# A graph layer's adjacency product on eight cores: item pieces on a second DMA queue, and h products behind a group's second unit

## The chip, the cores and the metric

The kernel runs on all 8 cores of one Trainium2 chip. Each core computes 1250 of the 10000 output rows by itself; the cores exchange nothing. The time is the device time of the slowest core in microseconds. Each execution gives one time; of the kernel before three are shown (185.29, 185.61 and 186.32, median 185.61).

## The reference

```python
def _L0_gnn_ref(user_feat, item_feat, adj, W_item, b_item, W_user, b_user):
    h = item_feat @ W_item.T + b_item
    b = user_feat @ W_user.T + b_user
    return jax.nn.relu(adj @ h + b)
x = _layernorm(x + _L0_gnn_ref(x, L0_gnn_item_feat, adj, ...), axis=-1)
```

x and item_feat are 10000 x 128 and adj is 10000 x 10000, all float32. adj @ h is nearly all of the work: 100 million adjacency words, of which each core reads 12.5 million (50 MB).

## The kernel before

**Tiling.** A core holds the transposed product: acc[s] is 128 features x up to 498 of its rows, in three ranges (498, 496 and 256 rows), each in a bank of PSUM for the whole run. The 10000 items are the contraction. They are cut into 79 blocks of up to 128, and the blocks into 21 groups: group 0 is the short block of 16 items, group 1 has two blocks, groups 2 to 20 have four each. The last four groups (17 to 20) are the tail, the first 17 the body.

**Units.** A unit is the piece of adjacency that one step works on. In the body it is one block by all 1250 rows (units 0 to 62: unit 0 is group 0, units 1 and 2 group 1, and so on in fours; group 13 is units 47 to 50, group 14 units 51 to 54, group 15 units 55 to 58, group 16 units 59 to 62). In the tail it is two blocks by one range of rows, all tail groups for the first range, then for the second, then for the third (units 63 to 86), so that a range is finished, normalised and stored while the next is still being summed.

**Splitting.** fp32 precision is kept by two parts. For each unit ScalarE (ACT) copies the raw words to adj_hi in fp32r (`split`, L521), VectorE (DVE) subtracts to get adj_lo (`rest`, L606), and TensorE (PE) sums three products, adj_hi with h_lo, adj_hi with h_hi, adj_lo with h_hi (`sum_unit`, L444): nine matmuls for a body unit. adj_hi and adj_lo are rings of 7500 words, six body units: a split waits until PE has used the unit six before.

**h.** For each group PE multiplies the item pieces by W_item (`h_of`, L423) into one of two PSUM banks, DVE adds the bias (`h_add`, L590), ACT makes h_hi (`h_split`, L510), and DVE h_lo (`h_rest`, L598). h_hi and h_lo have five slots, so h of a group can be made up to four groups ahead. `H_IN` (L199) says which h groups are made in which body group c: [2], [3], [4, 5], [6, 7], then c + 4. In group c PE runs `h_of` ahead of the group's first unit; DVE adds after its first rest and takes h_lo at the group's end; ACT makes h_hi at the group's end.

**Transfers.** SyncE (SP) issues nearly all loads, in one hand-written order (L339 to L377). The adjacency comes in 66 chunks (`load_chunk`, L361), mostly of 2048 words a partition (1 MB); chunks 31 to 35 have 2250 words (1125 KB), chunks 36 to 41 1250 words (625 KB), and those of the tail 996, 992 and 512 words. They go to `raw`, a buffer of 20000 words a partition that is filled in laps; a chunk waits until DVE has taken the rest of the last unit whose words it overwrites (`lo_ready`). Chunk 31 brings unit 48 and most of unit 49; chunk 32 the rest of 49, unit 50 and a part of 51; chunk 33 the rest of 51, unit 52 and a part of 53; chunk 34 the rest of 53, unit 54 and a part of 55. The item features come in 12 pieces (`load_items`, L349): pieces 0, 1, 2 are groups 0 and 1, group 2, group 3; piece i from 3 on is groups 2i - 2 and 2i - 1 (512 KB), and piece 11 is group 20 alone (256 KB). They go to three slots in turn, so that piece i waits until PE has made the h products of piece i - 3 (`h_product`). ScalarE's queue loads `item_side` (W_item and the bias) and piece 0 at the start, and stores one small block at the end. SP issues the others in the chunks' order: piece i stands just behind the first chunk of the body group in which its first h group is made, which puts pieces 3 to 11 behind chunks 3, 6, 8, 13, 18, 23, 28, 33 and 38.

Of the kernel before, what the change touches and what calls it, by code (L numbers as in the profile page):

```python
# [28 lines left out]
P = 128  # L29
# [161 lines left out]
ITEM_SLOTS = 3  # L191
# [5 lines left out]

H_FIRST = 2
H_IN = [[2], [3], [4, 5], [6, 7]] + [[c + TAIL_GROUPS] for c in range(4, BODY)]  # L199
assert [g for gs in H_IN for g in gs] == list(range(H_FIRST, len(GROUPS)))  # L200


# [43 lines left out]
def build(nc, adj_t, item_t, item_consts, user_consts, out):  # L246
    ctx = ExitStack()
    with ctx:
# [89 lines left out]
        @block.sync  # L338
        def _(sp):  # L339
            def load_items(i):  # L340


                if i >= ITEM_SLOTS:
                    first, n = ITEM_PIECES[i - ITEM_SLOTS]
                    sp.wait_ge(h_product, first + n)
                first, n = ITEM_PIECES[i]
                words = sum(group_words(g) for g in range(first, first + n))
                at = P * sum(group_words(g) for g in range(first))
                sp.dma_start(items[:, i % ITEM_SLOTS, 0:words],  # L349
                             item_t[at:at + P * words].rearrange("(p w) -> p w", p=P)  # L350
                             ).then_inc(item_loaded[i % ITEM_SLOTS], 16)

            def load_chunk(c):
                chunk = CHUNKS[c]


                before = max(RAW_BEFORE[c], FIRST_UNIT_OF_CHUNK[c - LOADS] if c >= LOADS else -1)
                if before >= 0:
                    sp.wait_ge(lo_ready, before + 1)
                src = adj_t[chunk.dram:chunk.dram + chunk.parts * chunk.pitch].rearrange("(p w) -> p w", p=chunk.parts)  # L360
                sp.dma_start(raw[0:chunk.parts, chunk.at:chunk.at + chunk.words], src[:, 0:chunk.words]  # L361
                             ).then_inc(raw_loaded[c % LOADS], 16)


            load_chunk(1)
            load_chunk(0)
            load_items(1)
            loaded = 2
            for c in range(2, len(CHUNKS)):


                while loaded < len(ITEM_PIECES) and stage_of_piece(loaded) <= GROUP_OF_CHUNK[c - 1]:
                    load_items(loaded)
                    loaded += 1
                if GROUP_OF_CHUNK[c] == X_GROUP and GROUP_OF_CHUNK[c - 1] < X_GROUP:
                    sp.dma_start(user_side[:, :], user_consts).then_inc(user_side_loaded, 16)
                load_chunk(c)  # L377

            first, rows = RANGES[0]
            sp.wait_ge(o_ready, 1)  # L380
            sp.dma_start(out[first:first + 3 * P, :].rearrange("(q p) d -> p q d", p=P), o[:, 0, 0:3, :]
                         ).then_inc(out_stored, 16)
            sp.dma_start(out[first + 3 * P:first + rows, :], o[0:rows % P, 0, 3, :]).then_inc(out_stored, 16)

            first, rows = RANGES[1]
            sp.wait_ge(o_ready, 4)
            sp.dma_start(out[first:first + 3 * P, :].rearrange("(q p) d -> p q d", p=P), o[:, 1, 0:3, :]
                         ).then_inc(out_stored, 16)

            first, rows = RANGES[LAST]  # L390
            sp.wait_ge(last_o_ready, len(row_blocks(LAST)))
            sp.dma_start(out[first:first + rows, :].rearrange("(q p) d -> p q d", p=P), o[:, LAST, 0:rows // P, :]
                         ).then_inc(out_stored, 16)
            sp.wait_ge(out_stored, 16 * (2 * LAST + 1))
# [13 lines left out]
        def _(pe):  # L408
# [75 lines left out]
            for g in range(H_FIRST):  # L484
                h_of(g)
            for c in range(BODY):
                for g in H_IN[c]:
                    h_of(g)
                for u in GROUP_UNITS[c]:
                    sum_unit(u)  # L490
                if c == X_GROUP:
                    x_term()
            for u in TAIL_UNITS:
# [6 lines left out]
        @block.scalar  # L500
        def _(act):
            def h_split(g):

                _, blocks, parts = GROUPS[g]

                act.wait_ge(h_sum_ready, g + 1)

                if g >= H_SLOTS:
                    act.wait_ge(unit_used, GROUP_UNITS[g - H_SLOTS][-1] + 1)
                nc.scalar.copy(h_hi[0:parts, g % H_SLOTS, 0:blocks, :], h_sum[0:parts, g % H_SUM_SLOTS, 0:blocks, :]  # L510
                               ).then_inc(h_hi_ready, 1)

            def split(u):

                for c in CHUNKS_OF_UNIT[u]:
                    if FIRST_UNIT_OF_CHUNK[c] == u:
                        act.wait_ge(raw_loaded[c % LOADS], 16 * (c // LOADS + 1))

                if SPLIT_BEFORE[u] >= 0:
                    act.wait_ge(unit_used, SPLIT_BEFORE[u] + 1)  # L520
                nc.scalar.copy(split_of(adj_hi, u), raw_of(UNITS[u])).then_inc(hi_ready, 1)  # L521

            def spread_first():

                act.wait_ge(y_centred, 1)
                for q, n in row_blocks(0):
                    last = nc.scalar.activation(squares[0:n, q // P, :], ps_y[0][0:n, q // P, :], ACT.Square,
                                                accum_out=sum_sq[0:n, q // P:q // P + 1])
                last.then_inc(sum_sq_ready, 1)
                act.wait_ge(sum_sq_ready, 1)  # L530
                for q0, q1, n in row_parts(0):
                    last = nc.scalar.activation(std[0:n, 0, q0:q1], sum_sq[0:n, q0:q1], ACT.Sqrt,
                                                bias=eps_col[0:n, 0:1], scale=1.0 / D)
                last.then_inc(std_ready, 1)

            def deviation(s):

                blocks = len(row_blocks(s))
                act.wait_ge(moments_ready, 4 * (s - 1) + blocks)
                nc.scalar.activation(std[:, s, 0:blocks], moments[:, s, 0:blocks, 1], ACT.Sqrt,  # L540
                                     bias=eps_col[:, 0:1], scale=1.0).then_inc(std_ready, 1)

            def scale_rows(s, ks):

                act.wait_ge(shift_ready, s)
                for k in ks:
                    n = row_blocks(s)[k][1]
                    nc.scalar.activation(o[0:n, s, k, :], turned(s, k, n), ACT.Identity,  # L548
                                         bias=shift[0:n, s, k:k + 1], scale=rstd[0:n, s, k:k + 1]).then_inc(o_ready, 1)

            act.dma_start(item_side[:, :], item_consts).then_inc(item_side_loaded, 16)  # L551
            words = sum(group_words(g) for g in range(ITEM_PIECES[0][1]))
            act.dma_start(items[:, 0, 0:words], item_t[0:P * words].rearrange("(p w) -> p w", p=P)
                          ).then_inc(item_loaded[0], 16)
            act.wait_ge(eps_ready, 1)
            nc.scalar.activation(std[:, 0, 0:1], eps_col[:, 0:1], ACT.Sqrt)  # L556
            for g in range(H_FIRST):
                h_split(g)
            for c in range(BODY):
                for n, u in enumerate(GROUP_UNITS[c]):  # L560
                    split(u)
                    if n == 0:
                        for g in H_IN[c][:-1]:
                            h_split(g)
                h_split(H_IN[c][-1])
            for u in TAIL_UNITS:
                split(u)
                if u == LAST_UNIT[0] + NORM_END:
                    spread_first()
            deviation(1)  # L570
            scale_rows(1, [0, 1])
            deviation(LAST)
            scale_rows(1, [2, 3])


            act.wait_ge(o_ready, 5)
            first, rows = RANGES[1]
            act.dma_start(out[first + 3 * P:first + rows, :], o[0:rows % P, 1, 3, :]).then_inc(out_stored, 16)

        @block.vector  # L580
        def _(dve):
# [94 lines left out]
            for c in range(BODY):  # L676
                for n, u in enumerate(GROUP_UNITS[c]):
                    rest(u)
                    if n == 0:
                        for g in H_IN[c][:-1]:  # L680
                            h_add(g)
                            h_rest(g)
                        h_add(H_IN[c][-1])
                h_rest(H_IN[c][-1])
                if c == X_GROUP:

                    dve.wait_ge(consts_ready, 1)
# [2 lines left out]
                                            ).then_inc(w_res_ready, 1)  # L690
            for u in TAIL_UNITS:
                rest(u)
                for s in range(len(RANGES) - 1):
                    if u == min(LAST_UNIT[s] + SUM_END[s], LAST_UNIT[s + 1]):
                        residual(s)
# [57 lines left out]
```

## Time and profile before

| | |
|---|---|
| median of three executions | 185.61 us (185.29 to 186.32) |
| the profiled execution's own time | 184.45 us |
| its longest span, core 1 (first to last instruction) | 182.4 us; all cores 181.6 to 182.4 |
| PE, DVE, ACT busy, core 1 | 167.7, 142.8, 111.6 us |
| moved by DMA, core 1 | 56.75 MB, mean 311 GB/s |
| granted TensorE clock, mean of the span | 0.973 to 0.995 of full |

The profile is of one execution. Its times are microseconds from the first instruction of the core's span; the execution's own time is 2.05 us more than the longest span. Busy time of PE is modelled from pipelined matmuls and isn't PE at its peak. SPq and ACTq are the parts of SyncE and ScalarE that issue DMAs. The slices are 40 equal parts of the span, 4.56 us each.

### The profile page before, as it was taken

Reading aid. Unit: us, or ns where it says so; the run is one execution under the profiler, and the core shown is the slowest. Engines: PE = TensorE matmul, PEld = TensorE weight load, DVE = VectorE, ACT = ScalarE, POOL = GpSimd, SP = SyncE. Lnnn points to the kernel's source line nnn. Section 1 sums busy time; section 2 is a strip of 40 time slices with the busy share of each in tenths; the row PEclk is TensorE's granted clock in tenths of the full one; section 3 lists DMA queues with packets and bytes.
Section 4 is the critical chain, followed back from the end, with each engine's and each line's share of the span. In section 5 each row is a group of like instructions: output and inputs, shape, how many; then the busy total and the mean of one; then the engine's idle time right before and its main releaser. Section 6 shows DMA issues by size and latency. Waiting matters only on the chain.

```text
span 182.4 us, 2401 instructions; the slowest of 8 cores (181.6 to 182.4 us)
## 1 busy us (share of the span) xinstructions
PE 167.7 (92%) x894; PEld 141.1 (77%) x894; DVE 142.8 (78%) x158; ACT 111.6 (61%) x126; POOL 1.1 (1%) x8
## 2 busy tenths in 40 slices
PE   5388999999999999999989999979999999999980
PEld 1277979797788888898868886868788888887970
DVE  0168697978597989788779886786997997789983
ACT  3047392838484767477375936392986766779813
POOL 2000000000000000000000000000000000000000
PEclk9996999999999999999999999999999999999996
DMA  5999999999999999999999999999999999999503
GB/s 180 285 297 346 325 349 331 345 340 341 341 345 340 340 367 328 320 314 323 355 349 335 346 345 317 342 341 328 321 341 343 336 299 330 318 361 341 157 0 84
DMA packets 12739, 56.75 MB, mean 311 GB/s; under 512 B 1350, under 2 KB 2856, under 8 KB 8888
## 3 DMA queue, kind: packets, MB, share of 16 engines
q1 hardware_dynamic: 12312, 56.27, 92.6%
q10 hardware_dynamic: 416, 0.33, 0.7%
q8 instruction: 7, 0.11, 0.2%
q14 instruction: 4, 0.03, 0.0%
HBM read 55.96 MB, written 0.64 MB: 310 GB/s over the span
## 4 chain that ended last, share of the span: by engine, by line
DMA 47%; PE 43%; DVE 4%; ACT 3%; issue 1%; ACTq 0%; SPq 0%; DVEq 0%
DMA raw<-adj_t 43%; PE acc L444 37%; PE ps_h L423 4%; DMA items<-item_t 3%; ACT adj_hi L521 3%; DVE adj_lo L606 2%; PE acc L456 1%; DVE h_sum L590 1%; PE ps_y L465 0%; ACT o L548 0%; DVE y L615 0%; PE ps_y L476 0%; DVE o L663 0%; ACTq L551 0%; ACT h_hi L510 0%
## 5 line engine op out<-in xcount | busy, mean ns | idle before, releaser
L521 ACT CAST adj_hi<-raw 128x1250 fp32r<-128x1250 f32 (+4 forms) x87 | 97.1, 1141 | 46.1 <-DMA raw<-adj_t 45.9
L606 DVE TENSOR_TENSOR adj_lo<-raw,adj_hi 128x1250 fp32r<-128x1250 f32 (+4 forms) x87 | 113.4, 1336 | 15.2 <-ACT adj_hi L521 15.1
L444 PE MATMUL acc<-adj_hi,h_lo 128*128 128x496 f32 (+3 forms) x237 | 62.0, 365 | 4.1 <-ACT adj_hi L521 4.0
L444 PE MATMUL acc<-adj_lo,h_hi 128*128 128x496 f32 (+3 forms) x237 | 60.9, 360 | 0.3
L444 PE MATMUL acc<-adj_hi,h_hi 128*128 128x496 f32 (+3 forms) x237 | 59.8, 355 | 0.0
L444 PEld LDWEIGHTS acc<-adj_hi,h_lo 128*128 128x128 f32 (+1 forms) x237 | 40.0, 192 | 11.6 <-issue 5.1
L444 PEld LDWEIGHTS acc<-adj_lo,h_hi 128*128 128x128 f32 (+1 forms) x237 | 40.0, 191 | 8.9 <-DVE adj_lo L606 3.4
L444 PEld LDWEIGHTS acc<-adj_hi,h_hi 128*128 128x128 f32 (+1 forms) x237 | 40.2, 191 | 6.0
L590 DVE TENSOR_TENSOR h_sum<-ps_h,item_side 128x512 f32<-128x512 f32 (+2 forms) x21 | 13.8, 657 | 16.0 <-PE ps_h L423 15.9
L423 PE MATMUL ps_h<-item_side,items 128*128 128x128 f32 (+1 forms) x158 | 22.2, 289 | 4.0 <-DMA items<-item_t 4.0
L423 PEld LDWEIGHTS ps_h<-item_side,items 128*128 128x128 f32 (+1 forms) x158 | 20.3, 201 | 6.1 <-issue 5.5
L510 ACT CAST h_hi<-h_sum 128x512 fp32r<-128x512 f32 (+2 forms) x21 | 12.4, 592 | 16.0 <-DVE h_sum L590 16.0
L598 DVE TENSOR_TENSOR h_lo<-h_sum,h_hi 128x512 fp32r<-128x512 f32 (+2 forms) x21 | 13.8, 655 | 2.9 <-ACT h_hi L510 2.9
L481 PE MATMUL ps_y<-warm 128*128 128x512 bf16 x5 | 2.3, 626 | 1.2 <-DVE warm L668 1.2
L615 DVE SCALAR_TENSOR_TENSOR y<-acc,user_side 128x128 f32<-128x128 f32 (+2 forms) x4 | 2.1, 540 | 1.1 <-PE acc L444 1.1
L548 ACT ACTIVATE o<-ps_y,shift,rstd 128x128 f32<-128x128 f32 (+1 forms) x4 | 1.6, 457 | 1.3 <-DVE shift L656 1.3
L556 ACT ACT_TABLE_LOAD x1 | 1.3, 1283 | 1.7 <-PEq L746 1.7
L456 PE MATMUL acc<-user_side,w_user_res 128*128 128x498 f32 (+2 forms) x6 | 2.3, 513 | 0.0
L540 ACT ACTIVATE std<-moments,eps_col 128x4 f32<-128x4 f32 (+1 forms) x2 | 0.6, 296 | 2.7 <-DVE moments L643 2.7
L481 PEld LDWEIGHTS ps_y<-warm 128*128 128x128 bf16 x5 | 0.6, 133 | 2.1 <-DVE warm L668 1.2
L456 PEld LDWEIGHTS acc<-user_side,w_user_res 128*128 128x128 f32 x6 | 1.1, 190 | 0.9 <-issue 0.9
L476 PE MATMUL ps_y<-ident,y 128*128 128x128 f32 (+1 forms) x5 | 0.9, 277 | 0.5 <-DVE y L615 0.5
(30 smaller groups left out, 12.2 us busy)
## 6 DMA issues: line engine op xcount, KB each, us to landing
raw<-adj_t SPq DMA_DIRECT2D x25, 1024.0 KB, 25.7
raw<-adj_t SPq DMA_DIRECT2D x5, 1125.0 KB, 28.6
items<-item_t SPq DMA_DIRECT2D x8, 512.0 KB, 25.5
raw<-adj_t SPq DMA_DIRECT2D x8, 498.0 KB, 19.3
raw<-adj_t SPq DMA_DIRECT2D x8, 496.0 KB, 18.6
raw<-adj_t SPq DMA_DIRECT2D x6, 625.0 KB, 27.6
raw<-adj_t SPq DMA_DIRECT2D x8, 256.0 KB, 14.1
raw<-adj_t SPq DMA_DIRECT2D x2, 784.0 KB, 28.5
```

What stands on the lines that cost most here:

```text
L423: last = nc.tensor.matmul(ps_h[g % 2][0:parts, b, :], items[:, i % ITEM_SLOTS, at:at + parts], w_item_t, start=True, stop=True)
L444: last = nc.tensor.matmul(acc[s][:, 0:rows], weights[0:unit.parts, h_slot, unit.b0 + b, :], moving[0:unit.parts, at:at + rows], start=not ...
L456: nc.tensor.matmul(acc[s][:, 0:rows], w_user_res[:, :], x_t[:, first:first + rows], start=False, stop=False)
L481: nc.tensor.matmul(ps_y[0][:, :, :], warm[:, 0:P], warm[:, :], start=True, stop=True)
L510: nc.scalar.copy(h_hi[0:parts, g % H_SLOTS, 0:blocks, :], h_sum[0:parts, g % H_SUM_SLOTS, 0:blocks, :]).then_inc(h_hi_ready, 1)
L521: nc.scalar.copy(split_of(adj_hi, u), raw_of(UNITS[u])).then_inc(hi_ready, 1)
L548: nc.scalar.activation(o[0:n, s, k, :], turned(s, k, n), ACT.Identity, bias=shift[0:n, s, k:k + 1], scale=rstd[0:n, s, k:k + 1]).then_inc( ...
L556: nc.scalar.activation(std[:, 0, 0:1], eps_col[:, 0:1], ACT.Sqrt)
L590: nc.vector.tensor_tensor(h_sum[0:parts, g % H_SUM_SLOTS, 0:blocks, :], ps_h[g % 2][0:parts, 0:blocks, :], bias, ALU.add).then_inc(h_sum_r ...
L598: nc.vector.tensor_tensor(h_lo[0:parts, g % H_SLOTS, 0:blocks, :], h_sum[0:parts, g % H_SUM_SLOTS, 0:blocks, :], h_hi[0:parts, g % H_SLOTS ...
L606: nc.vector.tensor_tensor(split_of(adj_lo, u), raw_of(UNITS[u]), split_of(adj_hi, u).bitcast(FP32), ALU.subtract).then_inc(lo_ready, 1)
L615: nc.vector.scalar_tensor_tensor(out=y[:, first + q:first + q + n], in0=acc[s][:, q:q + n], scalar=b_user_col, in1=x_t[:, first + q:first ...
```

## The change

SP keeps item pieces 1 and 2 and loses pieces 3 to 11, with their waits for h products. ACT issues those on its own DMA queue, each behind the first split of the body group before the one in which its first h group is made (piece 10 behind unit 47, piece 11 behind unit 55), after the same wait on `h_product`. Piece 3 comes behind unit 1, piece 4 behind unit 3, piece 5 behind unit 7.

In group c PE now runs `h_of` behind the group's second unit (behind the first in group 0, which has one). DVE's `h_add` comes at the end of the group, and ACT's `h_split` and DVE's `h_rest` of it follow the second unit of the next group; those of the last body group follow the first tail unit. The matmuls and the elementwise work are the same in number and size, and so are all bytes.

```diff
+SP_ITEM_PIECES = 2
+H_UNIT = [min(1, GROUPS[c][1] - 1) for c in range(BODY)]
...
             def load_items(i):
-                if i >= ITEM_SLOTS:
-                    first, n = ITEM_PIECES[i - ITEM_SLOTS]
-                    sp.wait_ge(h_product, first + n)
                 first, n = ITEM_PIECES[i]
...
             load_items(1)
-            loaded = 2
+            load_items(2)
             for c in range(2, len(CHUNKS)):
-                while loaded < len(ITEM_PIECES) and stage_of_piece(loaded) <= GROUP_OF_CHUNK[c - 1]:
-                    load_items(loaded)
-                    loaded += 1
...
             for c in range(BODY):
-                for g in H_IN[c]:
-                    h_of(g)
-                for u in GROUP_UNITS[c]:
+                for n, u in enumerate(GROUP_UNITS[c]):
                     sum_unit(u)
+                    if n == H_UNIT[c]:
+                        for g in H_IN[c]:
+                            h_of(g)
...
+            def load_items(i):
+                first, n = ITEM_PIECES[i - ITEM_SLOTS]
+                act.wait_ge(h_product, first + n)
+                first, n = ITEM_PIECES[i]
+                words = sum(group_words(g) for g in range(first, first + n))
+                at = P * sum(group_words(g) for g in range(first))
+                act.dma_start(items[:, i % ITEM_SLOTS, 0:words],
+                              item_t[at:at + P * words].rearrange("(p w) -> p w", p=P)
+                              ).then_inc(item_loaded[i % ITEM_SLOTS], 16)
...
+            loaded = SP_ITEM_PIECES + 1
...
                 for n, u in enumerate(GROUP_UNITS[c]):
                     split(u)
                     if n == 0:
-                        for g in H_IN[c][:-1]:
+                        while loaded < len(ITEM_PIECES) and stage_of_piece(loaded) <= c + 1:
+                            load_items(loaded)
+                            loaded += 1
+                    if n == H_UNIT[c] and c > 0:
+                        for g in H_IN[c - 1]:
                             h_split(g)
-                h_split(H_IN[c][-1])
             for u in TAIL_UNITS:
                 split(u)
+                if u == TAIL_UNITS[0]:
+                    for g in H_IN[BODY - 1]:
+                        h_split(g)
...
                     rest(u)
-                    if n == 0:
-                        for g in H_IN[c][:-1]:
-                            h_add(g)
+                    if n == H_UNIT[c] and c > 0:
+                        for g in H_IN[c - 1]:
                             h_rest(g)
-                        h_add(H_IN[c][-1])
-                h_rest(H_IN[c][-1])
+                for g in H_IN[c]:
+                    h_add(g)
...
                 rest(u)
+                if u == TAIL_UNITS[0]:
+                    for g in H_IN[BODY - 1]:
+                        h_rest(g)
```

## Rows read from the trace of the kernel before

**Rows 1.** Page, core 1: busy us (share of span) and instructions by engine.

```profile
PE 167.7 (92%) x894; PEld 141.1 (77%) x894; DVE 142.8 (78%) x158; ACT 111.6 (61%) x126; POOL 1.1 (1%) x8
```

**Rows 2.** Page: DMA tenths and GB/s in 40 slices; q10's packets, MB, share.

```profile
DMA  5999999999999999999999999999999999999503
GB/s 180 285 297 346 325 349 331 345 340 341 341 345 340 340 367 328 320 314 323 355 349 335 346 345 317 342 341 328 321 341 343 336 299 330 318 361 341 157 0 84
...
q10 hardware_dynamic: 416, 0.33, 0.7%
```

**Rows 3.** Waits, core 1: who waited for whom: us total, times, longest.

```profile
ACT adj_hi L521 <- DMA raw<-adj_t: 45.9, 42, 3.5
...
PE acc L444 <- ACT adj_hi L521: 4.0, 7, 1.0
...
SPq L361 <- DVE adj_lo L606: 96.8, 48, 5.6
...
SPq L349 <- PE ps_h L423: 6.3, 2, 5.8
```

**Rows 4.** Chain that ended last, core 1: start us, us, what.

```profile
49.63 0.89 PE ps_h L423 x8
50.53 6.86 PE acc L444 x36
...
98.77 28.06 DMA raw<-adj_t
```

**Rows 5.** The same chain of core 0.

```profile
90.19 28.25 DMA raw<-adj_t
...
176.81 0.61 DVE y L615 x2
```

**Rows 6.** Timeline, core 0: start us, us, engine, line, operation, count [idle before].

```profile
112.92 1.23 ACT L521 CAST adj_hi<-raw 128x1250 fp32r<-128x1250 f32 x1
...
119.83 0.81 PE L444 MATMUL acc<-adj_hi,h_lo 128*128 128x498 f32 x3 [0.62 <-ACT adj_hi L521]
...
121.72 2.37 ACT L521 CAST adj_hi<-raw 128x1250 fp32r<-128x1250 f32 x2 [0.37 <-DMA raw<-adj_t]
...
127.93 0.80 PE L444 MATMUL acc<-adj_hi,h_lo 128*128 128x498 f32 x3
```

**Rows 7.** Timeline, core 1, SyncE's queue: start us, us of issuing.

```profile
2.58 0.92 SPq L361 DMA_DIRECT2D raw<-adj_t  x2
9.27 0.33 SPq L349 DMA_DIRECT2D items<-item_t  x1
...
108.40 3.81 SPq L349 DMA_DIRECT2D items<-item_t  x1
...
122.77 6.71 SPq L361 DMA_DIRECT2D raw<-adj_t  x1
```

**Rows 8.** Windows, core 0: us, busy of each engine, PE clock, DMA share, GB/s.

```profile
4.00:8.00 4.00, 0.00 (x0) 0.00 (x0) 0.00 (x0) 0.00 (x0) 0.00 (x0) 1.00 0.94 233
8.00:14.00 6.00, 4.65 (x20) 3.73 (x20) 2.85 (x6) 1.83 (x3) 0.00 (x0) 1.00 1.03 305
```

**Rows 9.** DMA issues, core 1: count, KB each, median us from issue to landing.

```profile
items<-item_t SPq DMA_DIRECT2D x8, 512.0 KB, 25.5
...
items<-item_t ACTq DMA_DIRECT2D x1, 136.0 KB, 6.2
```

**Rows 10.** Issues by tile, core 1: duration ns min/median/max, first and last start.

```profile
L361 SPq DMA_DIRECT2D raw<-adj_t x66: 327/644/6714, 0.7 to 160.8; - x66
...
L553 ACTq DMA_DIRECT2D items<-item_t x1: 453/453/453, 1.2 to 1.2; - x1
```

**Rows 11.** Timeline, core 1: unit 53's matmuls, splits of 55 to 57, unit 56.

```profile
128.24 0.81 PE L444 MATMUL acc<-adj_hi,h_lo 128*128 128x498 f32 x3 [0.44 <-ACT adj_hi L521]
...
129.78 3.51 ACT L521 CAST adj_hi<-raw 128x1250 fp32r<-128x1250 f32 x3
...
134.65 0.73 PE L444 MATMUL acc<-adj_hi,h_lo 128*128 128x498 f32 x3
```

## The prediction

> **What bounds the kernel now.** I read the views from the whole to the place where the end is set. The page's busy table [rows 1] gives PE 92% of the span, DVE 78% and ACT 61%: PE looks like the bound. The slices of the span say otherwise: the 16 DMA engines are full from the second slice to the 37th, at about 340 GB/s [rows 2]. The waits name what each engine lacks: ACT waited 45.9 us in 42 pieces for adjacency chunks, and PE only 4.0 us in all for ACT's splits [rows 3]. So two paces lie close together. In the body PE does four units in 6.86 us and one group of h products in 0.89 us [rows 4], 7.75 us a group. A group's bytes are 2.56 MB of adjacency and 0.26 MB of items; at about 0.34 MB/us [rows 2] that is 8.3 us. The transfers are the slower ones, and PE lives on its lag until it meets them. Behind the body no item pieces are left, and PE falls behind the transfers.
>
> The end is thus the maximum, over all chunks, of "the chunk lands, plus one split, plus all PE work that is left". The chain shows which chunk it is. On core 0 chunk 32 (issued at 90.19) lands at 118.43, ACT splits unit 49, PE starts it at 119.83 after 0.62 us of idling [rows 5, 6], and from there PE is busy until the last residual at 176.81 [rows 5]. Core 1, the slowest by 0.1 us, hangs on chunk 34 (98.77 + 28.06 = 126.83 [rows 4]), and PE idles only 0.44 us ahead of its first unit [rows 11]. The other cores' chains have the same form, four of them with chunk 32. The profiled execution took 184.45 us, 2.05 more than the longest span, and 1.16 less than the median of the runs shown, 185.61; I take the sum on the profiled one and carry the difference over.
>
> **The change part by part.**
>
> **SP's waits for h products go.** They cost SP 6.3 us in two pieces, against 96.8 us for DVE [rows 3], all of it in the first 15 us: SP issues nothing between 3.5 and 9.27 us [rows 7]. Behind those its waits show none: in the body they were long fulfilled. With them gone, SP issues chunks 4 to 10 from 3.5 us on. That pays only if the DMA engines lacked work. On core 0 their share was 0.94 from 4 to 8 us and 1.03 from 8 to 14, so they were hardly idle, yet they moved 233 and 305 GB/s, against the 340 of later slices [rows 2, 8]. Under 340 that is 35 x 6 us = 210 KB, or 0.6 us, in the stretch where the queue ran low, and 107 x 4 us = 428 KB, or 1.3 us, before it; but before 8 us enough was queued, and the rows of those transfers are short. No row shows whether a fuller queue would lift the rate. Bounds 0 and 1.9 us; I take 0.4, nearer to the 0.6. It shifts every later landing forward, so it counts in full.
>
> **Nine item pieces move from SP's queue to ACT's.** Their bytes stay. What changes is who stands ahead of whom. Before, a piece stood in one queue with the chunks and landed 25.5 us after its issue, behind every chunk issued before it [rows 9]: piece 10 had its place between chunks 33 and 34. Now ACT issues piece 10 behind the split of unit 47, which ends at 114.15 on core 0 [rows 6], with chunk 32 still 4.3 us from landing, and nothing ahead of it on its own queue. If the two queues share the engines, its 0.52 MB go ahead of parts of chunks 31 to 33, and each later byte up to the piece's old place comes up to 0.52 / 0.34 = 1.54 us later. It depends on the share: with one row of the piece (4 KB) for each row of a chunk (9 KB) it gets a third, and chunk 32 slips by d with d = (4.3 + d) / 3, so 2.1, which is capped at 1.54; if 2 us of the landing time is not moving bytes, d = (2.3 + d) / 3 = 1.15. Bounds 0 (the piece yields to the chunks) and 1.54; I take 1.3.
>
> The Trainium skill (DMA: Bandwidth & Descriptors, section "Queues, rings and completion order") says that SP and ACT each own one ring on every DMA engine and that the engine takes turns between rings, packet by packet; by that rule the slip is near its cap, and its section "Issuing engines are not separate DMA queues" speaks against any gain in bandwidth. In this trace the second queue, q10, carried 0.33 MB in all [rows 2], so hardly any of it is seen here.
>
> On core 0 chunk 32 has no slack: the end moves by all of it. Chunk 33 slips too, by 1.54: it landed at 121.7 [rows 6]; with 1.54 of slip and 1.38 for the split and its handing over unit 51 could start at 124.6, and now h18 stands behind unit 52 rather than ahead of unit 51, so unit 53 starts at 124.6 + 3.43 + 0.89 = 128.9, against 127.93: 1.0 us, less than chunk 32's. Chunk 34 lands behind piece 10 in both kernels and doesn't slip. On core 1, where it was the last, chunk 32's slip passes PE's 0.44 us of idling there and leaves up to 0.9. So core 0 sets the term: +1.3 us. Earlier pieces slip the chunks before them in the same way, but a slip is lost at the end only if PE doesn't idle after it; its 4.0 us of idling lie in seven pieces [rows 3], the last of them behind these. Piece 11 is 0.26 MB, 0.77 us, and the units that it meets were split well ahead of PE (unit 56 on core 1 was ready at 132.2, its turn came at 134.65 [rows 11]): nothing.
>
> **ACT issues nine DMAs.** One issue took ACT 0.45 us, and SP 0.33 where it wasn't held up [rows 10]; nine are 4 us beside 45.9 us of waiting. Behind each issue the second unit's split is queued; and ACT waits for chunks in 42 places [rows 3]. Cost 0. Without that cover it would be 0.45 us once, on the last chunk to bind. Its waits for h products are fulfilled: piece 10 wants group 13, whose product PE made four groups earlier. But SP's own issues took up to 6.7 us late in the body, where its chunks are smaller and more of them in flight (the issue of piece 11 took 3.81) [rows 7, 10]; no row shows whether ACT's would share that. Bounds 0 and 6.7; I take 0, as its queue holds one piece at a time, and keep the rest as a rival.
>
> **h products behind a group's second unit.** PE does the same 21 groups, 0.89 us each, two of them (h19, h20) behind unit 53 as before. DVE's sum now ends the group, and ACT's and DVE's splits of it follow a unit pair later; an h group is used four groups on, 31 us, so that lag is free. At the start it is a gain: unit 1's split no longer stands behind h2, so PE can start it sooner by under 1 us. That is lost again wherever PE next waits for a chunk, as it does in seven places [rows 3]. So 0 either way. At the end of group 16 DVE waits for h20's product while two more units lie ready for PE, 3.4 us of work; DVE's sum and next rest take less: 0.
>
> **Sum:** +1.3 - 0.4 = +0.9; and as one of the two ends of the slip is much the nearer (1.54 against 0), while the other isn't excluded, I round to +0.8. 184.45 + 0.8 = 185.25, and 185.61 + 0.8 = **186.4 us**. The measurement can tell about 0.5%, 0.93 us, from no change.
>
> **The rivals.**
>
> Faster: **the early fill pays in full.** With seven more chunks queued from 4 us on the engines run at 340 GB/s from the start and gain 1.9 us; from a gain of 1.3 us on it outweighs the slip. For it: 233 and 305 GB/s in the first 14 us; against it: the shares of 0.94 and 1.03 there [rows 8]. 185.61 - 1.9 + 0.5 (a small slip) = 184.2.
>
> Nothing moves: **the piece yields.** ACT's queue gets what the chunks leave, or the slip ends before chunk 32's last bytes; d = 0.4 at most, the fill gives 0.4 back. 185.6. The change then does what it says and no wait on the path was removed.
>
> Slower: **ACT is held in its issues** as SP is. SP was held for 3.81 us in one issue and 6.71 in another, both behind 100 us [rows 7, 10]. Behind unit 55 ACT would be held from 131.0 on; unit 56's slack is 2.4 us [rows 11], so a hold decides from there on: 3.81 costs 1.4 us and 6.7 costs 4.3, on top of the forecast's 0.8. 188 to 191; I take 189. Earlier in the body SP's issues were mostly short (median 0.64 [rows 10]), which does no harm.
>
> Slower by far: **the piece queues behind all chunks** and lands 25.5 us after issue, where some 9.5 us are given (five units and an h group): 16 us of stall each, over 230 us. Against it: separate queues on the page, and the two first transfers on ACT's queue landed in 6.2 us or less [rows 9] though 640 KB went first on SP's.
>
> **How the numbers follow.** Forecast (+0.2 to +1.6, that is 185.8 to 187.2) 0.42; nothing moves 0.24; fill pays 0.15; ACT held 0.15; queued behind 0.04. Range 184.1 to 189.2: from the fill's end to ACT's, leaving out the extremes. Faster by over 0.5% (below 184.7): the fill, and a little of the others, 0.18. Within: all of "nothing moves" less that little, and the lower half of the forecast, 0.43. Slower: 0.39.
>
> **What would show it.** The GB/s between 8 and 14 us: the fill. The item pieces' time to landing on ACT's queue: some 5 to 8 us if they share, 25 if not. Chunk 32's landing on core 0, 1 us later against 118.43, and PE's idle time ahead of unit 49, from 0.62 to some 2: the slip. ACT's issue durations: 0.33 to 0.5 or several us. PE unbroken from about 121 us to the last residual. I am wrong if chunk 32 lands as early as before, or if something other than a landing starts PE's last unbroken stretch.

## The result, and the profile after

The changed kernel takes 186.42 us in the median of 20 executions, against 185.52 us of the kernel before in 20 beside them: the ratio is 1.0046, with a 95% interval of 1.0029 to 1.0062, or +0.85 us. In a later comparison on another chip (12 and 35 executions) it was 1.0018, interval 0.9990 to 1.0046. The time is that of the slowest of eight cores, and the slowest lies 1.1 to 1.6 us above the mean of the cores, by chance a different one each time. So the experiments below are read by a steadier number too: **the mean of the eight spans, averaged over the executions**. By it the changed kernel costs +0.61 +- 0.09 us on the second chip (184.96 against 184.35; +- is the standard error throughout). The three chips of the experiments differ by up to 1.9 us for the same kernel, so that every difference is taken on one chip.

One caution on the two profiles: that of before was of an execution 1.1 us under its median, that of after (187.57 us) of one 1.15 us over it. Their difference of 3.1 us isn't the change's.

The page's queues and the DMA issues of the changed kernel, core 3 (the slowest); columns as in [rows 2] and [rows 9]:

```profile
q10 hardware_dynamic: 1712, 4.78, 8.0%
...
raw<-adj_t SPq DMA_DIRECT2D x25, 1024.0 KB, 26.3
...
items<-item_t ACTq DMA_DIRECT2D x8, 512.0 KB, 9.9
```

The second queue now carries 4.78 MB instead of 0.33, and a piece lands 9.9 us after its issue, where it took 25.5 [rows 9]. A chunk issued on SP's queue still takes 26 us. What fills the 9.9 us stands in the queues' packets (packets, MB, share of the 16 engines), here of core 0 around piece 10, which is issued at 111.50: first from 111.5 to 115 us, then from 116 to 120. q1 is SP's queue, q10 ACT's.

```profile
q1 hardware_dynamic: 149, 1.17, 103.1%
...
q1 hardware_dynamic: 112, 0.92, 63.9%
q10 hardware_dynamic: 109, 0.44, 33.1%
```

In the first 3.5 us behind its issue nothing of the piece moves. From then on the queues share as I assumed, a packet of the piece for a packet of the chunks: 0.44 of 1.36 MB is a third.

The issues by tile, core 0 (duration in ns, min/median/max, as in [rows 10]):

```profile
L527 ACTq DMA_DIRECT2D items<-item_t x9: 334/335/352, 9.7 to 130.4; - x9
```

None of ACT's nine issues took over 0.352 us on this core, though SP's own still took up to 4.5 us in the same trace. ACT isn't held.

The window of core 0 from 8 to 14 us, which answers to the second of [rows 8]:

```profile
8.00:14.00 6.00, 3.82 (x12) 3.11 (x13) 2.86 (x5) 4.11 (x5) 0.00 (x0) 1.00 1.02 319
```

14 GB/s more between 8 and 14 us than before (305), and 10 more on the mean of the cores (316 against 306): 0.06 MB, under 0.2 us. By chunk 10 nothing is left of it.

The chain that ended last on core 0, which answers to [rows 5]:

```profile
91.86 27.44 DMA raw<-adj_t
...
177.16 0.61 DVE y L630 x2
```

And its timeline, which answers to [rows 6]:

```profile
111.50 0.33 ACTq L527 DMA_DIRECT2D items<-item_t  x1
...
119.32 2.37 ACT L518 CAST adj_hi<-raw 128x1250 fp32r<-128x1250 f32 x2 [2.37 <-DMA raw<-adj_t]
...
120.69 0.81 PE L440 MATMUL acc<-adj_hi,h_lo 128*128 128x498 f32 x3 [0.40 <-ACT adj_hi L518]
...
123.19 2.37 ACT L518 CAST adj_hi<-raw 128x1250 fp32r<-128x1250 f32 x2 [1.50 <-DMA raw<-adj_t]
...
124.57 0.81 PE L440 MATMUL acc<-adj_hi,h_lo 128*128 128x498 f32 x3
...
126.86 2.37 ACT L518 CAST adj_hi<-raw 128x1250 fp32r<-128x1250 f32 x2 [0.78 <-DMA raw<-adj_t]
...
128.37 1.06 PE L419 MATMUL ps_h<-item_side,items 128*128 128x128 f32 x8
129.18 0.81 PE L440 MATMUL acc<-adj_hi,h_lo 128*128 128x498 f32 x3
```

ACT issues piece 10 at 111.50, one DMA beside the split of unit 46; unit 47's, behind which it stands in the program, starts at 112.64. Chunk 32 lands at 119.30 (118.43 before), chunk 33 at 123.17 (121.69), chunk 34 at 126.84 (126.52): the two that were overtaken are 0.9 and 1.5 us late, the next 0.3. PE starts unit 49 at 120.69 (119.83), unit 51 at 124.57, and behind h18 unit 53 at 129.18 (127.93). The residual starts at 177.16, only 0.35 later than before: when PE runs 1.25 us later, the splits are ready for it, and the short waits inside its matmuls go (0.3 us at unit 53, whose third product waited for DVE before, and 0.6 us around 165 us).

Yet core 0 ends 0.7 us later, and not 0.35: the stretch behind the residual has grown too. The span and the last store of core 0, before and after:

```profile
core 0: 182.3 us, clock 0.982
...
179.72 0.38 SPq L392 DMA_DIRECT2D out<-o  x1
...
core 0: 183.0 us, clock 0.997
...
180.06 0.38 SPq L388 DMA_DIRECT2D out<-o  x1
```

From the residual (176.81 [rows 5] and 177.16) to the end of the span it is 5.5 us before and 5.8 after. The last store is issued 2.9 us behind the residual in both; the rest, 2.6 us before, takes 2.9. On the mean of the eight cores the stretch is 5.60 us before and 5.88 after, and every core has it (5.5 to 5.7 against 5.8 to 6.0). So about 0.3 us of the change's cost is made by no chunk's landing.

On the mean of the eight cores (each landing is an issue plus its time to landing), in us:

| chunk | 10 | 24 | 28 | 29 | 31 | 32 | 33 | 34 | 65 (last) |
|---|---|---|---|---|---|---|---|---|---|
| before | 43.8 | 91.3 | 103.7 | 108.5 | 114.4 | 117.9 | 121.1 | 126.2 | 173.0 |
| after | 43.8 | 92.0 | 106.1 | 109.3 | 115.3 | 119.4 | 123.5 | 126.8 | 173.6 |

The slip stands out against its neighbours: +2.4 at chunk 28 (piece 9) and +2.4 at 33 (piece 10), between +0.6 and +0.9 at 29, 31 and 34. The +0.5 to +0.7 under all of it, to the last chunk, is at least partly the luck of the two executions.

### The profile page after: what moved, and what is told of

Same layout as the page of the kernel before. It is cut to its first block, busy times and chain, and to the rows that moved or that the text cites. A ratio compares the mean times of both kernels' runs of the same rounds, so it can differ in the third digit from the quotient of the medians.

```text
span 185.5 us, 2401 instructions; the slowest of 8 cores (182.4 to 185.5 us)
## 1 busy us (share of the span) xinstructions
PE 168.0 (91%) x894; PEld 142.2 (77%) x894; DVE 142.0 (77%) x158; ACT 112.0 (60%) x126; POOL 1.1 (1%) x8
## 3 DMA queue, kind: packets, MB, share of 16 engines
q10 hardware_dynamic: 1712, 4.78, 8.0%
## 4 chain that ended last, share of the span: by engine, by line
DMA 48%; PE 34%; DVE 11%; ACT 3%; issue 1%; ACTq 0%; DVEq 0%
DMA raw<-adj_t 44%; PE acc L440 30%; DVE adj_lo L621 8%; DMA items<-item_t 4%; PE ps_h L419 4%; ACT adj_hi L518 3%; DVE h_sum L605 2%; DVE h_lo L613 1%; PE ps_y L461 0%; ACT o L556 0%; DVE y L630 0%; PE ps_y L472 0%; DVE o L678 0%; ACTq L559 0%; ACT h_hi L507 0%
```

## Experiments

Each label's mean span is compared with that of the kernel before on the same chip. The last column is the stretch from the start of the last residual to the end of the span, on the mean of the eight cores of the profiled execution; it is 5.60 in the kernel before.

| run | pieces on ACT's queue | other edit | ratio (95%) | mean span, us | residual to end, us |
|---|---|---|---|---|---|
| e0_after | 3 to 11 | none | 1.0018 (0.9990 to 1.0046) | +0.61 +- 0.09 | 5.89 |
| e1_h_only | none | | 0.9988 (0.9956 to 1.0019) | -0.02 +- 0.09 | 5.54 |
| e2_queue_only | 3 to 11 | old h places | 1.0019 (0.9986 to 1.0053) | +0.55 +- 0.12 | 5.86 |
| e3_two_ahead | 3 to 11 | a group earlier | 1.0056 (1.0027 to 1.0084) | +0.81 +- 0.09 | 5.88 |
| e4_last_on_sp | 3 to 9 | | 1.0051 (1.0022 to 1.0080) | +0.70 +- 0.12 | 6.12 |
| e4b, the same again | 3 to 9 | | 1.0025 (0.9998 to 1.0051) | +0.64 +- 0.08 | 6.17 |
| e5_act_10_11 | 10, 11 | | 1.0020 (0.9992 to 1.0048) | +0.41 +- 0.09 | 5.58 |
| e6_act_3_5 | 3 to 5 | | 1.0001 (0.9971 to 1.0030) | -0.03 +- 0.06 | 5.53 |
| e7_act_6_9 | 6 to 9 | | 1.0002 (0.9977 to 1.0026) | -0.01 +- 0.11 | 5.57 |
| e8_old_h | 10, 11 | old h places | 1.0029 (1.0000 to 1.0058) | +0.42 +- 0.07 | 5.56 |
| e9_late_10 | 3 to 11 | h18 a group later | 1.0035 (1.0007 to 1.0063) | +0.60 +- 0.08 | 5.88 |
| e10_sp_early_10 | none | SP issues piece 10 early | 1.0048 (1.0019 to 1.0077) | +0.83 +- 0.10 | 5.54 |

e1 to e4 ran on one chip, e0 and e5 to e7 on a second, e4b and e8 to e10 on a third. All results of this table but e2's and e8's have the changed kernel's h places.

The last column goes by kernel and not by chip. It is 5.5 to 5.6 wherever SP still issues some of pieces 3 to 9, as the kernel before does; 5.9 where SP issues nothing from piece 3 on, as in the changed kernel; and 6.1 to 6.2 where it issues pieces 10 and 11 but none of 3 to 9. Each profile is of one execution, but its cores agree within 0.3 us (except one of e4b, with 6.7). So every mean span of the second kind holds about 0.3 us, and those of e4 and e4b nearly 0.6, that stand behind the last residual. What in SP's program makes them is not shown.

**The h products alone (e1).**

```diff
 # the changed kernel, with SyncE's block of the kernel before, and without:
-                    if n == 0:
-                        while loaded < len(ITEM_PIECES) and stage_of_piece(loaded) <= c + 1:
-                            load_items(loaded)
-                            loaded += 1
```

> The h products stand where the changed kernel has them, all item pieces stay on SP's queue in their old order. Slip theory (the loss comes from chunks 32 and 33 landing later, as piece 10 now goes ahead of them): chunk 33 lands as before (121.1 on the mean of the cores), unit 51 could start at 122.5, and with 3.43 us for units 51 and 52 and 0.89 for h18 unit 53 is free at 126.8, ahead of the 127.6 that chunk 34 allows; ratio to the kernel before 1.000. Theory of the h place (h18 behind unit 52 costs by itself): 0.5 to 0.9 us more, 1.003 to 1.005.

Measured: -0.02 us. Moving the h products costs and gains nothing; the whole loss comes with moving the pieces.

**The queue alone (e2).**

```diff
 # the kernel before, with SyncE's block and ScalarE's load_items of the changed one:
                 for n, u in enumerate(GROUP_UNITS[c]):
                     split(u)
                     if n == 0:
+                        while loaded < len(ITEM_PIECES) and stage_of_piece(loaded) <= c + 1:
+                            load_items(loaded)
+                            loaded += 1
                         for g in H_IN[c][:-1]:
```

> Item pieces from the fourth on go through ACT's queue as in the changed kernel, the h products stay ahead of a group's first unit. Slip theory: chunks 32 and 33 slip by 0.9 and 1.7 us as in the changed kernel, h18 is then done in the gap ahead of unit 51, so chunk 33 no longer sets the end and chunk 32 does: 0.4 to 0.9 us more than before, 1.002 to 1.005, a little under the changed kernel's 1.0046. Theory of the h place: 1.000. A third thing can happen: a piece takes some 10 us to land and is wanted only four units on here, so PE may wait for items, 1 to 2 us; the waits would name it.

Measured: +0.55 us, in the range of the slip theory, though about 0.3 of it stands behind the residual. In its profile the last idle time of PE stands ahead of unit 49 on seven of eight cores, 0.7 to 2.9 us: chunk 32, and PE doing h18 ahead of unit 51 doesn't wait for chunk 33 any more.

**A piece two groups ahead (e3).**

```diff
-                        while loaded < len(ITEM_PIECES) and stage_of_piece(loaded) <= c + 1:
+                        while loaded < len(ITEM_PIECES) and stage_of_piece(loaded) <= c + (2 if c >= 4 else 1):
```

> The changed kernel, but from group 4 on ACT issues a piece two groups ahead instead of one, so that piece 10 goes behind unit 43 and lands by some 114 us, ahead of chunk 32. Slip theory: chunks 32 and 33 land by 0.9 and 1.7 us earlier than in the changed kernel, PE's last unbroken stretch starts with chunk 34, and the ratio to the kernel before is 1.000 (within 0.2%); the earlier slip, at chunks 27 to 30, is caught up. Theory of the rate (two queues at work lower the rate of all bytes by some 0.4%, 0.6 us at chunk 34): nothing changes against the changed kernel, 1.003 to 1.005.

Measured: +0.81 us, not 0. My expectation was wrong by its own theory, and the profile shows where: chunk 32 lands at 121.5 on the mean of the cores (119.5 in e1, same chip) and chunk 33 at 125.3 (122.8). A piece that is issued earlier doesn't let the slip pass before chunk 32; its bytes stay ahead of every chunk up to its old place, behind chunk 33. Issuing earlier makes more chunks late, and makes them late by all of the piece. Without the 0.3 us behind the residual it is +0.5, against +0.3 for the changed kernel.

**Seven of the nine pieces (e4, and e4b on another chip).**

```diff
 # the changed kernel; pieces 10 and 11 go back to SyncE
+LATE_PIECE = 10
...
+            loaded = LATE_PIECE
             for c in range(2, len(CHUNKS)):
+                while loaded < len(ITEM_PIECES) and stage_of_piece(loaded) <= GROUP_OF_CHUNK[c - 1]:
+                    load_items(loaded)
+                    loaded += 1
...
-                        while loaded < len(ITEM_PIECES) and stage_of_piece(loaded) <= c + 1:
+                        while loaded < LATE_PIECE and stage_of_piece(loaded) <= c + 1:
```

> The changed kernel, but pieces 10 and 11 are issued by SP in their old places, behind chunks 33 and 38; pieces 3 to 9 stay on ACT's queue. Slip theory: the loss is all in piece 10, so the ratio to the kernel before is 1.000, and chunk 33 lands with no slip beside chunks 31 and 34. Theory of the rate: seven of nine pieces still go through the second queue, so at least three quarters of the loss stay, 1.003 or more.

> The kernel of e4 a second time (pieces 3 to 9 on ACT's queue, 10 and 11 on SP's), since its 0.7 us doesn't fit the two parts 3 to 5 and 6 to 9, which cost nothing each. If the parts add up, 0.0 to 0.2 us in the mean span; if they act together, 0.7 again, and a second cause is left beside the slip.

Measured: +0.70 and +0.64 us. Chunks 32 and 33 do land in time (on the third chip at 118.3 and 121.6, against 119.2 and 123.2 in e8), and yet the loss stays. It stands behind the residual. Of e4b, core 0:

```profile
176.86 0.61 DVE y L638 x2
...
179.94 0.38 SPq L396 DMA_DIRECT2D out<-o  x1
...
core 0: 182.8 us, clock 0.993
```

SP issues the last store 3.1 us behind the residual, where the kernel before takes 2.9, and the end comes 2.9 us behind that, where it took 2.6. Over the eight cores the stretch is 6.12 (e4) and 6.17 us (e4b), against 5.60. That leaves about 0.2 and 0.1 us of the two losses ahead of the residual, hardly more than the standard errors. So the slip theory holds for these seven pieces, and a second cost stands beside the slip that neither theory had.

**The parts one by one (e0, e5, e6, e7), on one chip.** The edit is the list:

```diff
 # e1's kernel
+ACT_PIECES = [10, 11]      # e5; [3, 4, 5] in e6, [6, 7, 8, 9] in e7
...
-                    load_items(loaded)
+                    if loaded not in ACT_PIECES:
+                        load_items(loaded)
...
+                    if n == 0:
+                        while loaded < len(ITEM_PIECES) and stage_of_piece(loaded) <= c + 1:
+                            if loaded in ACT_PIECES:
+                                load_items(loaded)
+                            loaded += 1
```

> The changed kernel again, beside its parts. By the first comparison its slowest core takes 1.0046 of the time before; the spans' mean over the 8 cores should be 0.5 to 0.9 us above the kernel before's. The sum of the three parts that are run with it should come to that.

> The changed kernel's h places; only pieces 10 and 11 go through ACT's queue, pieces 3 to 9 stay with SP in their old order. Slip theory (chunks 32 and 33 behind piece 10): the whole loss, 0.5 to 0.9 us in the mean span, 1.003 to 1.005. Rival (each piece costs by being on the second queue, wherever it is): two ninths, under 0.2 us, 1.001.

> The changed kernel's h places; only pieces 3, 4 and 5 go through ACT's queue, and SP issues chunks 4 to 10 without a wait. Slip theory and theory of the fill: nothing or a small gain, 0.998 to 1.000, since PE catches up with the transfers later. Rival (each piece costs): a third, 0.25 us, 1.0015. Rival of the start (the early queue order leaves the transfers behind for good): 0.3 us or more, 1.002.

> The changed kernel's h places; only pieces 6 to 9 go through ACT's queue. Slip theory: 1.000, as every chunk that slips lands ahead of piece 9's old place and chunk 28 had slack. Rival (each piece costs): four ninths, 0.35 us, 1.002.

Measured: +0.61 for all nine; +0.41, -0.03 and -0.01 for the three parts, 0.37 in sum. Pieces 10 and 11 cost the same on two chips (e8: +0.42). The rest is what stands behind the residual: the kernel with all nine pieces has 0.3 us more there than any of its parts (last column). Pieces 3 to 5, with SP issuing chunks 4 to 10 from 3.5 us on, neither gain nor lose: the early fill isn't there. The two parts that make up e4 cost nothing alone, as they do together in e4 but for its stretch behind the residual, which neither part has. The timelines of core 3 say what the last idle time of PE is, first with no piece on ACT's queue (e1), then with 10 and 11 (e5):

```profile
130.32 0.82 PE L449 MATMUL acc<-adj_hi,h_lo 128*128 128x498 f32 x3 [0.55 <-ACT adj_hi L527]
```

```profile
123.28 0.81 PE L451 MATMUL acc<-adj_hi,h_lo 128*128 128x498 f32 x3 [1.37 <-ACT adj_hi L529]
```

In e1 it is unit 53, chunk 34's first, which is the last idle place of the body on four of its cores, and unit 49 is that on none; in e5 it is unit 49, chunk 32's, 1.37 us.

**Place or queue (e10).** The same early place for piece 10, but on SP's queue:

```diff
 # e1's kernel
+EARLY = (10, 32)
...
-                while loaded < len(ITEM_PIECES) and stage_of_piece(loaded) <= GROUP_OF_CHUNK[c - 1]:
+                while loaded < len(ITEM_PIECES) and (stage_of_piece(loaded) <= GROUP_OF_CHUNK[c - 1] or (loaded, c) == EARLY):
```

> The changed kernel's h places, every piece on SP's queue in its old place but piece 10, which SP issues ahead of chunk 32 instead of behind chunk 33. There is no second queue in the body. Place theory (what costs is that piece 10's 0.52 MB go ahead of chunks 32 and 33): both land 1.5 us later, against no change of chunks 31 and 34, unit 53 is free at 122.8 + 1.5 + 1.38 + 3.43 + 0.89 = 130.0 against the 129.45 that chunk 34 allows, and chunk 32 gives 119.5 + 1.5 + 1.38 + 7.75 = 130.1: the mean span grows by 0.4 to 0.9 us. Queue theory (a second queue at work costs by itself): 0.0.

Measured: +0.83 +- 0.10 us, with no second queue in the body at all. Of core 3, the splits and unit 49's first matmuls:

```profile
119.50 2.38 ACT L528 CAST adj_hi<-raw 128x1250 fp32r<-128x1250 f32 x2 [3.13 <-DMA raw<-adj_t]
```

```profile
120.88 0.81 PE L450 MATMUL acc<-adj_hi,h_lo 128*128 128x498 f32 x3 [1.75 <-ACT adj_hi L528]
```

ACT waits 3.13 us for chunk 32 and PE 1.75. On all eight cores the last idle time of PE is the one ahead of unit 49 (five of eight in the changed kernel, the other three ahead of unit 51). The place of the piece among the chunks is enough to cost this time, and its full slip costs more than the 1.0 us or so that chunk 32 gets from ACT's queue. Its stretch behind the residual is the kernel before's (5.54 us), so all of it is the slip's. This is the run that shows the cause of what pieces 10 and 11 cost.

**The old h places with pieces 10 and 11 (e8).**

```diff
 # the kernel before
-                while loaded < len(ITEM_PIECES) and stage_of_piece(loaded) <= GROUP_OF_CHUNK[c - 1]:
+                while loaded < LATE_PIECE and stage_of_piece(loaded) <= GROUP_OF_CHUNK[c - 1]:
...
+                        while loaded < len(ITEM_PIECES) and stage_of_piece(loaded) <= c + 1:
+                            load_items(loaded)
+                            loaded += 1
```

> The kernel before, with pieces 10 and 11 alone on ACT's queue and the h products in their old places. If the h place takes part (h18 behind unit 52 instead of in the gap ahead of unit 51), the loss is smaller than the 0.4 us that the same two pieces cost with the new places: only chunk 32 is then late, 0.0 to 0.3. If it doesn't, 0.4 again.

Measured: +0.42 us, the same as with the new places. That h18 stands behind unit 52 plays no part; unit 49 is the place where all eight cores of this run idle last.

**Piece 10 later (e9).**

```diff
-H_IN = [[2], [3], [4, 5], [6, 7]] + [[c + TAIL_GROUPS] for c in range(4, BODY)]
+H_IN = [[2], [3], [4, 5], [6, 7]] + [[c + TAIL_GROUPS] for c in range(4, 14)] + [[], [18, 19], [20]]
```

> The changed kernel with h18's place moved from group 14 to group 15 (beside h19), so that ACT issues piece 10 behind unit 51 instead of unit 47, when chunks 32 and 33 have landed. All nine pieces are still on ACT's queue. Place theory: chunks 32 and 33 land as in the version with every piece on SP's queue; chunk 34 lands earlier but 0.89 us more of PE's work stands behind it: mean span within 0.2 us of the kernel before, against 0.6 for the changed kernel. Queue theory: still 0.6. It can go wrong if the piece lands later than 9.5 us after its issue; then PE waits for items ahead of h18.

Measured: +0.60 us, about 0.3 of it behind the residual and 0.3 ahead of it, as in the changed kernel. Chunks 32 and 33 do land as without the slip (118.1 and 121.3 on the mean), but the slip has moved: piece 10 is now issued at 121.4 and lands at 130.5, chunk 34 is 1.8 us earlier than in e10 and chunk 35 only 0.6. Of core 0:

```profile
131.31 0.81 PE L440 MATMUL acc<-adj_hi,h_lo 128*128 128x498 f32 x3 [0.66 <-ACT adj_hi L518]
```

That is unit 55, the first that needs chunk 35; four cores idle there last, with h18 and h19 both still to be done behind it. So this run doesn't tell place from queue as it was meant to. It suggests that each place where pieces overtake chunks has its own chunk that becomes the last. Many stand near it: even in e1, with no piece on ACT's queue, the cores' last idle times of the body lie ahead of units 36, 46, 53 and 55.

## Why the prediction was right, and where not

The time (186.4 against 186.42) and the direction are right, and so is the larger part's mechanism. That the sum came so near is luck: two terms were wrong, and a third cost wasn't in it. Step by step:

- **The end is set by one chunk's landing plus PE's unbroken work behind it.** Right up to the residual, and e10 shows it best: delay one chunk, and all cores start their last unbroken stretch at it.
- **Piece 10 goes ahead of chunks 32 and 33 and delays them; +1.3 us.** The slip is there, measured at 0.9 for chunk 32 and 1.5 for chunk 33 on core 0, where I took 1.3 and 1.54. As a term of the sum it was too large: pieces 10 and 11 cost +0.41 and +0.42 in two runs, a full slip of both chunks +0.83. What I left out: chunk 34 was only 0.0 to 0.3 us behind on the eight cores of the kernel before (its landing plus 1.38, against the start of unit 53), and PE's short waits inside its matmuls shrink when it runs later, so that 1.25 us at unit 53 came to 0.35 at the residual on core 0. The piece's share, a third, was right. Its times were off both ways: ACT issued it at 111.50 and not at 114.15, its first bytes came 3.5 us later, and it landed in 9.9 us instead of 5 to 8. The rule of the Trainium skill that I weighed (DMA: Bandwidth & Descriptors, "Queues, rings and completion order": engines take turns between rings) agrees with the trace, where 109 packets of the piece went beside 112 of the chunks from 116 to 120 us. That the slip would be near its cap held for chunk 33 and not for chunk 32, whose last bytes came before the piece was through.
- **Earlier pieces cost nothing.** Right for the chunks' landings and PE: e6 and e7 cost nothing, and e4 and e4b, with all seven of them on ACT's queue, 0.2 and 0.1 us ahead of the residual.
- **Nothing changes behind the residual.** This was not said, only taken: the account of the end stops at the last residual, and the sum has no term for what follows. It failed. The stretch from there to the end grew from 5.60 to 5.88 us, and to 6.12 and 6.17 in e4 and e4b, whose +0.70 and +0.64 are mostly this.
- **The early fill gives 0.4 back.** It gives nothing: e6 -0.03 +- 0.06, and chunks 4 and 10 land no earlier in the changed kernel. The engines were busy, and the low GB/s at the start isn't a short queue's.
- **ACT's nine issues are free, ACT isn't held.** Right: 0.334 to 0.352 us each on core 0.
- **h products behind the second unit: 0.** Right: e1.

So in the mean span +0.4 from the slip and +0.3 from behind the residual make up the measured 0.61, where the sum had +1.3, less a gain of 0.4 that doesn't exist. The rivals: "the fill pays" is refuted by e6, "ACT is held" and "queued behind all chunks" by the issue and landing times, "the piece yields" by the third of the traffic that it got and by the chunks that landed late.

**What stays open.** What lengthens the stretch behind the residual. It goes with what SP's program issues (last column of the table), and in e4b SP's last store is issued late, but no run changes SP's program alone. Also not tried: the changed kernel with fewer bytes in an item piece. A version that beats the kernel before was not found; e1 equals it.

## What to carry to other kernels

Where transfers fill the DMA engines and PE has no slack, moving a load to a second queue adds no bandwidth, and it changes who lands first: everything that is overtaken comes later by up to the piece's bytes, until the piece's old place in the order. Ask for each piece when its data is really wanted (on core 0 piece 10 landed at 123.3 in its old place, 0.3 us before h18 began; on ACT's queue it lay there from 121.8 to 128.4) and let it stand behind the loads whose consumers wait. Issuing it still earlier makes more loads late (e3), and a later place moved the loss to the next chunk (e9). Split a difference at a fixed point of the kernel, here the last residual, before explaining it: about half of this one stood behind it, and of e4's most. And read a change of some tenths of a per cent from the mean of the cores as well as from the slowest.

## What the runs showed of the hardware

A 512 KB load on a queue of its own, beside one that is always full (26 us from issue to landing at 0.34 MB/us, an estimated 8 to 9 MB), landed in 9.9 us (8.1 us for 256 KB). In piece 10's case on core 0 nothing moved in the first 3.5 us; then it got a third of the traffic, one 4 KB packet for each packet of a chunk, while transfers on the full queue kept their 26 us. SP's issues took up to 4.5 us in the same execution in which none of ACT's took over 0.352: the full queue held the engine that issues on it, not the other. In the versions in which SP issues none of pieces 3 to 9 the stretch behind the last residual was 0.3 or nearly 0.6 us longer; why is not shown. And for the same kernel the mean span was 182.46 us on one chip and 184.35 on two others, 1% apart, twice the effect of this change.
